# Relation rows put into PSUM ahead of the products or added by VectorE among the sort stages, and one addition a step in the later routing rounds

### What does this kernel compute?

```
# layer 0: per edge, the source row times the weights of the edge's type, plus the row of that type
S   = segment_sum(h[edge_src], edge_dst * 40 + edge_type)        # (6250, 40, 128)
agg = einsum('nrd,rdf->nf', S, relation_weights) + cnt @ rFeatures
h   = relu(agg * norm + (agg * norm) @ loop_weight)

# layer 3: eight capsules of 16 features, six rounds
xk = normalise(x.reshape(n, 8, 16)); z = xk[src]; u = xk
for _ in range(6):
    p   = softmax(sum(z * u[trg], axis=2), axis=1)
    agg = segment_sum((z * p[:, :, None]).reshape(-1, 128), trg)
    u   = normalise(agg.reshape(n, 8, 16) + xk)
```

### Which lines change?

In the first stage the three bf16 parts and their product go. The units from 26 on, up to a new end of the stretch, are divided: ScalarE copies the relation rows into PSUM for two units of three ahead of their product, which then accumulates onto them, and copies the unit out afterwards; VectorE adds the relation rows to the third as it reads it out, between sort passes, at places counted by the class `Pace` (a read-out for every 12 ticks, where an exchange counts 4). By the same count that stretch ends at unit 215 where it was 150, and the places of the 15 key transposes move. x is loaded in three parts of 8, 16 and 25 tiles, the first ahead of the edges; the relation rows come in five parts; and the transposes of x go between the first units. In the later rounds the four additions of a step become one over four neighbouring tiles: ScalarE clears two halves of PSUM in turn, TensorE accumulates each sum at a column read from a table into a register, and VectorE adds 512 columns, one place later in the step.

```diff
-            TOT, COL, PAST = 26, 28, 31
-            BACK = 150
-            TURNS = (65, 67, 74, 76, 83, 86, 93, 97, 104, 108, 115, 120, 127, 133, 140)
+            TOT, COL, PAST = 26, 28, 32
+            XA, XB = 8, 24
...
-            def biased(m):
-                return TOT <= m < BACK
+            class Pace:
+
+
+                EVERY = 12
+
+                def __init__(self):
+                    self.spent, self.next, self.turns = 0, TOT + 2 * UR, []
+
+                def due(self, ticks):
+                    self.spent += ticks
+                    if self.spent < self.EVERY:
+                        return None
+                    self.spent -= self.EVERY
+                    self.next += UR
+                    return self.next - UR
+
+                def turn(self):
+                    self.turns.append(self.next - UR + 2 + self.spent * UR // self.EVERY)
+                    return self.due(3)
+
+            EXCHANGE, NEGATE, READ, HALF_READ, TABLES = 4, 2, 5, 2, 8
...
+            TURNS, BACK = pace.turns, pace.next
+
+            def seeded(m):
+
+                return TOT <= m < BACK and m % UR != TOT % UR
...
+                    x_part(0, XA, 0)
                     sp.wait_ge(s_clear, 1)
                     edges_in(dst_e, dst_in, s_dst)
...
+                    read_out(TOT)
...
                     def exchange(bit, done=s_v):
                         a = halves(keys[now[0]][:], bit)
                         order(bit, a[:, :, 0, :], a[:, :, 1, :], done)
+                        spend(EXCHANGE)
...
                     for k in range(11, 18):
+                        turn_due()
                         dve.wait_ge(s_tu, 2 * (k - 11) + 1)
...
-                    for m in range(TOT, BACK):
+                    def seed(m):
+
+                        if m < TOT + UR:
+                            act.wait_ge(s_yv, m - UR + 1)
+                        g = m % UPT
+                        nc.scalar.activation(unit(m), rf_b[:, g * UW:(g + 1) * UW], ACT.Copy).then_inc(s_seed, 1)
+
+                    for g in range(UPT):
+                        act.wait_ge(s_rb[g], 16)
+                    seed(TOT + 1)
+                    seed(TOT + 2)
+                    for m in read_by_scalar:
                         act.wait_ge(s_y, m + 1)
                         if m >= YS:
                             act.wait_ge(s_yo[m % YS], 16 * (m // YS))
                         nc.scalar.activation(y_out[:, m % YS, :], unit(m), ACT.Copy).then_inc(s_ya, 1)
+                        if seeded(m + UR):
+                            act.wait_ge(s_ya, read_by_scalar.index(m) + 1)
+                            seed(m + UR)
...
                         t, g = divmod(m, UPT)
+                        if seeded(m):
+                            pe.wait_ge(s_seed, read_by_scalar.index(m) + 1)
                         if m < UPT:
                             pe.wait_ge(s_w[g], 16)
                         for h in range(2):
                             at, bank = g * UW + h * 512, m % UR * 2 + h
                             last = nc.tensor.matmul(ps[:, bank, :], x_t[:, t * P:(t + 1) * P], w0[:, at:at + 512],
-                                                    start=True, stop=not biased(m))
-                        if biased(m):
-                            for h in range(2):
-                                at, bank = g * UW + h * 512, m % UR * 2 + h
-                                last = nc.tensor.matmul(ps[:, bank, :], ones_k[:], rf_k[:, at:at + 512],
-                                                        start=False, stop=True)
+                                                    start=not seeded(m), stop=True, skip_group_check=seeded(m))
                         last.then_inc(s_y, 1)
...
-                            def add(r, g, a):
-                                if a == 0:
-                                    dve.wait_ge(s_sum, g + 1)
-                                if g or a:
-                                    dve.wait_ge(s_acc, g * OP + a)
-                                t = sums_of(r)[:, bass.ds(tiles[g % NO % 4 * OP + a], 1), :].rearrange("p t w -> p (t w)")
-                                v.tensor_tensor(t, ps[:, 4 + g % 2, a * D:(a + 1) * D], t, ALU.add)\
-                                 .then_inc(s_acc, 1)
+                            def add(r, g):
+                                dve.wait_ge(s_sum, g + 1)
+                                if g:
+                                    dve.wait_ge(s_acc, g)
+                                t = sums_of(r)[:, bass.ds(firsts[g % NO % 4], OP), :].rearrange("p t w -> p (t w)")
+                                v.tensor_tensor(t, ps[:, 4 + g % 2, :], t, ALU.add).then_inc(s_acc, 1)
...
+                            def clear(g):
+                                if g >= 2:
+                                    act.wait_ge(s_acc, g - 1)
+                                nc.scalar.activation(ps[:, 4 + g % 2, :], zero[:, 0:1].broadcast_to([P, OP * D]), ACT.Copy)\
+                                  .then_inc(s_zero, 1)
+
...
                                     hot(g)
+                                    clear(g)
...
                             def total(g):
                                 pe.wait_ge(s_msg, g + 1)
                                 pe.wait_ge(s_hot, g + 1)
-                                if g >= 2:
-                                    pe.wait_ge(s_acc, (g - 1) * OP)
+                                pe.wait_ge(s_zero, g + 1)
                                 for c in range(OC):
                                     last = nc.tensor.matmul(
-                                        ps[:, 4 + g % 2, c // 2 * D:(c // 2 + 1) * D], hots[:, g % WR, c, :],
-                                        msg[:, g % WR, c, :], start=c % 2 == 0, stop=c % 2 == 1)
+                                        ps[:, 4 + g % 2, bass.ds(cols[g % NO % 4 * OP + c // 2], D)], hots[:, g % WR, c, :],
+                                        msg[:, g % WR, c, :], start=False, stop=True, skip_group_check=True)
                                 last.then_inc(s_sum, 1)
```

More of the change, by code:

```diff
@@ L189, in gnn_resnorm_kernel @@
             pad_in = sb("pad_in", [P, NT, PS], fp32, ph)
[L190 to L193, removed]
             chunk_no = sb("chunk_no", [NT, NPAIR + 1], fp32, ph)
@@ L203, in gnn_resnorm_kernel @@
             pair_tmp = sb("pair_tmp", [1, NPAIR], fp32, ph)
-            rf_tab = nc.dram_tensor("rf_tab", [3, R * D], bf16, kind="Internal").ap()
             s_clear = sem("edge_arrays_cleared", ph)
@@ L214, in gnn_resnorm_kernel @@
             s_w = [sem(f"weights0_in_{g}", ph) for g in range(UPT)]
[L215 to L219, removed]
+            s_rb = [sem(f"relation_rows_spread_{g}", ph) for g in range(UPT)]
             s_dstf = sem("targets_as_floats", ph)
@@ L232, in gnn_resnorm_kernel @@
             s_ya = sem("y_copied_by_scalar", ph)
+            s_seed = sem("relation_rows_put_ahead", ph)
             s_yo = [sem(f"y_stored_{s}", ph) for s in range(YS)]
             y_view = y_tab.rearrange("(t p r) d -> t p (r d)", p=P, r=R)
-            def biased(m):
-                return TOT <= m < BACK
+            class Pace:
[13 more added lines that the diff above has]
+            EXCHANGE, NEGATE, READ, HALF_READ, TABLES = 4, 2, 5, 2, 8
+            pace = Pace()
+            for k in range(1, 18):
+                for bit in range(min(k, 10)):
+                    pace.due(EXCHANGE)
+                if k < 10:
+                    pace.due(NEGATE)
+                if k == 4:
+                    pace.due(TABLES)
+                if k >= 10:
+                    pace.turn()
+                if 10 <= k < 17:
+                    pace.due(READ)
+                    for bit in range(k - 9):
+                        pace.due(EXCHANGE)
+                    pace.turn()
+                    pace.due(HALF_READ)
+            TURNS, BACK = pace.turns, pace.next
+            def seeded(m):
+                return TOT <= m < BACK and m % UR != TOT % UR
+            read_by_scalar = [m for m in range(UNITS) if seeded(m)]
+            read_by_vector = [m for m in range(UNITS) if not seeded(m)]
             def wait_read_out(eng, m):
-                if biased(m):
-                    eng.wait_ge(s_ya, m - TOT + 1)
+                if seeded(m):
+                    eng.wait_ge(s_ya, read_by_scalar.index(m) + 1)
                 else:
-                    eng.wait_ge(s_yv, m + 1 if m < TOT else m - (BACK - TOT) + 1)
+                    eng.wait_ge(s_yv, read_by_vector.index(m) + 1)
             def unit(m):
@@ L258, in edges_in, with x_part, relation_rows @@
                               .then_inc(s_done, 16)
+                    def x_part(a, b, n):
+                        sp.dma_start(x_sb[:, a:b, :],
+                                     x_in[a * P:b * P, :].rearrange("(t p) d -> p t d", p=P)).then_inc(s_x[n], 16)
+                    def relation_rows(g):
```

(107 more changed lines are left out.)

### What does the profiler show before the change?

The page is one execution under the profiler, slowest core; times in us unless marked ns, Lnnn a source line. Parts: engine busy times, 40 slices in busy tenths (PEclk is TensorE's granted clock), DMA queues, the critical chain, the costliest instruction groups (busy, mean ns, idle before and its releaser), DMA issues. The chain is left out here.

```text
span 7890.7 us, 132621 instructions
## 1 busy us (share of the span) xinstructions
PE 5234.6 (66%) x35874; PEld 4539.1 (58%) x35874; DVE 5539.1 (70%) x13589; ACT 3188.4 (40%) x7134; POOL 5323.1 (67%) x4792
## 2 busy tenths in 40 slices
PE   8994444446777777333332255556698989989895
PEld 3343333334555556333332255556698989989895
DVE  7665555557888886444445555555798989989898
ACT  5302000005888873222221222222466656666564
POOL 0007777746777773777775477777587878878785
PEclk9995555557888878666666688766899999999998
DMA  6575555545555564333333344444676767767674
GB/s 239 204 280 131 131 146 131 130 83 145 138 139 138 137 130 67 88 81 81 79 81 52 95 129 128 130 130 126 155 222 187 222 186 222 222 187 222 188 221 130
DMA packets 954326, 1170.37 MB, mean 148 GB/s; under 512 B 261723, under 2 KB 825687, under 8 KB 953471
## 3 DMA queue, kind: packets, MB, share of 16 engines
q1 hardware_dynamic: 819378, 857.83, 35.7%
q0 software_dynamic: 129024, 301.43, 17.6%
q10 hardware_dynamic: 5200, 2.62, 0.1%
HBM read 894.88 MB, written 266.49 MB: 147 GB/s over the span
## 5 line engine op out<-in xcount | busy, mean ns | idle before, releaser
L568 POOL DMA_INDIRECT ring<-y_tab,y_row x880 | 844.6, 960 | 839.0 <-POOLq L104 570.8
L2590 PE MATMUL ps<-u,wide_r 128*128 x9280 | 1140.7, 277 | 129.2 <-issue 88.6
L2590 PEld LDWEIGHTS ps<-u,wide_r 128*128 128x128 f32 x9280 | 1092.2, 193 | 131.3 <-issue 131.3
L2602 PE MATMUL ps<-msg_r,hots_r 128*128 128x128 f32 x9280 | 1135.4, 275 | 21.3 <-POOL msg_r L2423 21.3
L2165 POOL DMA_INDIRECT z_r<-x_tab,src_row x880 | 856.5, 973 | 408.1 <-issue 267.9
L2423 POOL TENSOR_TENSOR msg_r<-zo_r,share_r 128x1024 f32<-128x1024 f32 x580 | 1122.8, 1936 | 12.0 <-DVE share_r L2475 9.1
L2602 PEld LDWEIGHTS ps<-msg_r,hots_r 128*128 128x128 f32 x9280 | 1082.6, 192 | 26.5 <-POOL msg_r L2423 25.2
L1367 POOL DMA_INDIRECT ring_e<-t_tab,src_p x928 | 889.0, 958 | 299.7 <-issue 277.4
L1784 POOL DMA_INDIRECT ring_e<-t_tab,src_row x880 | 840.0, 955 | 271.9 <-issue 267.9
L2431 POOL TENSOR_TENSOR prod_r<-prod_r 128x512 f32<-128x512 f32 x580 | 734.8, 1267 | 414.6 <-DVE prod_r L2453 413.6
L850 PE MATMUL ps<-ring,hots 128*128 128x129 f32 x1760 | 453.2, 438 | 677.6 <-issue 448.1
(11 more groups left out here) (322 smaller groups left out, 9115.2 us busy)
## 6 DMA issues: line engine op xcount, KB each, us to landing
zo_r<-zo_tab SPq DMA_DIRECT2D x2320, 192.0 KB, 2.8
y_tab<-y_out SPq DMA_DIRECT2D x250, 512.0 KB, 2.6
zo_tab<-z_r SPq DMA_DIRECT2D x110, 512.0 KB
hot_bytes_e<-hb_tab SPq DMA_DIRECT2D x464, 64.0 KB
dl_b<-dl_tab SPq DMA_DIRECT2D x220, 128.0 KB, 3.8
zo_tab<-hot_bytes SPq DMA_DIRECT2D x220, 128.0 KB
hb_tab<-hot_bytes SPq DMA_DIRECT2D x220, 128.0 KB
hot_bytes_e<-hb_tab SPq DMA_DIRECT2D x55, 512.0 KB
```

Source lines behind the costliest of these rows:

```text
L568: nc.gpsimd.indirect_dma_start(out=ring[:, s, c, 0:width], out_offset=None, in_=table, in_offset=bass.IndirectOffsetOnAxis(ap=rows[:, q * ...
L2590: last = nc.tensor.matmul(ps[:, 2 * (g % 2) + c // 4, c % 4 * D:(c % 4 + 1) * D], wide[:, g % WR, c, :], u[:, bass.ds(tiles[g % NO % 4 * O ...
L2602: last = nc.tensor.matmul(ps[:, 4 + g % 2, c // 2 * D:(c // 2 + 1) * D], hots[:, g % WR, c, :], msg[:, g % WR, c, :], start=c % 2 == 0, st ...
```

### How long did it take before?

| what | value |
|---|---|
| time, median of 3 runs | 7898.23 us (7896.95 to 7900.64) |
| profiled execution | 7892.49 us, span 7890.7 us |
| busy, share of the span | PE 66%, DVE 70%, ACT 40%, POOL 67% |
| first stage: first product at, first gather of the next stage at | 32.0 us, 574.68 us |
| later rounds: mean granted TensorE clock between their boundaries | 1.00 of full speed |

### What happened to the run time?

The edit saved 1.2% of the run time.

| | before | after |
|---|---|---|
| time, median of 4 runs each | 7899.43 us (7896.95 to 7901.82) | 7807.14 us (7802.71 to 7812.46) |
| ratio to before, 95% interval | | 0.9882 [0.9869, 0.9895] |
| span of the profiled execution | 7890.7 us | 7805.2 us |
| first product of unit 26 at | 79.0 us | 84.2 us |
| first gather of the y table at | 574.7 us | 495.3 us |

The kernel is 92 us faster. The traces put 79.4 us of it into the first stage and 15.9 us into the later rounds. The layers between, which nobody touched, are 9.9 us longer in this pair of traces. The two traces are only 85.5 us apart, since the profiled execution before took 7892.49 us, 7 us less than the median of its runs.

The account below looks back on a forecast made before the run. VectorE was to bound the first stage's sort: 78, 15, 345, 10, 35 units at 1.71 and 4 make about 512 us instead of 574, gaining 62. With TensorE-bound later rounds at zero: 7836 us, between 7806 and 7866.

Parts of the forecast that it names:

- the stretch: First stage, units 26 to 214: VectorE's sort and relation-row additions were to take about 345 us, TensorE alone 323 plus transposes.
- VectorE takes part of it back: First stage: at most about 98 us to win, but VectorE's sort and 63 units' additions (77 us) leave a gain of 62.
- the time to unit 26: First stage, its beginning: counting passes and their read-backs hold unit 26 back to about 78 us, as before.
- the tables: First stage, term of the sum after unit 26 is reached: 15 us.
- the list arithmetic: First stage, term of the sum following VectorE's sort: 10 us.
- the last units: First stage, end: 35 units at 1.71 us each.
- the drain: First stage, last term of the sum: 4 us.
- waits for turned keys: First stage, sort: VectorE waits 15 times for keys transposed by TensorE, about 4 us each before, shortened to 2.5 us.
- zero from the later rounds: Second stage: TensorE stays the limit at 3.57 us a step, so one addition for four gains zero.
- The relation product's share: First stage, TensorE: removing the extra product from 124 units gives at most 0.8 us each, about 98 us.
- The strongest way to end slower: Later rounds: the register column delays TensorE's issue by 0.15 us or more in 580 steps, 87 us, giving 7923 us.
- The start gave nothing: First stage, before unit 26: 49 counting passes of 1.15 us and their read-backs leave no gain.

### Why was the prediction right, and 30 us too small?

The change made the kernel 92 us faster (7899.43 to 7807.14 us); forecast was 62 us, 7836 us, with a range of 7806 to 7866. That the range holds the time is partly luck: its lower end is 1.1 us away, and two steps failed in the same direction, 17 us in the first stage and 14 to 16 us in the later rounds.

**Main cause.** TensorE bounds the first stage, before and after. Before the change, 124 of its 250 units carried a second product for the relation rows and came every 2.44 us instead of 1.71, which is about 91 us in all (0.73 us a unit). The change takes that product off TensorE, and it also arranges VectorE's work so that TensorE hardly waits for it: from 94 to 422 us its waits for other engines come to 0.2 us, and behind the sort it waits 2.4 us once. Both are needed. With only the product left out of the kernel before, the kernel came down by 47.8 us, mostly because TensorE then stood 37.6 us at the fixed places in its order where it transposes the keys, waiting for the sort. With the whole new first stage alone it came down by 77.5 us. How much of the 30 us between them is due to the new places of the transposes, and how much to VectorE's read-outs among the sort passes, was not measured apart. The later rounds alone gave 14.2 us.

**The step that failed: VectorE takes part of it back.** The prediction let VectorE set the pace of the stretch in which it sorts and reads out 63 units, at 345 us, and took 62 us as the result. The stretch took 326.5 us (94.6 to 421.1). Of the sum's terms, the time to unit 26 came out at 84.2 us (78 forecast), the tables 10.4 (15), the stretch 326.5 (345), the list arithmetic 11.9 (10), the last units 57.7 (60) and the drain 4.6 (4). The one large miss is the stretch, 18.5 us. Its forecast held 308 us of VectorE's work and 37.5 us of waits for turned keys (keys that TensorE had transposed), 2.5 us each. Measured were some 294 us of work with the small gaps in it, 16.7 us of waits over 14 turns, 1.2 us each, of which one set of eight transposes alone takes about 1.04, and 16.0 us of other waits, mostly at the read-outs, which the sum had at nothing. So VectorE waited 33 us in all, nearly as much as forecast, and the shorter waits for keys alone don't explain the miss. What failed is the path. The prediction had TensorE's own time as well, 323 us for units 26 to 214 plus the transposes, and passed over it because VectorE's was longer. TensorE's is what came: 342 us from its first product of unit 26 to that of unit 215. With half of VectorE's read-out work in the stretch taken away, 33.6 us, the first gather came only 1.9 us earlier. So TensorE, not VectorE, set the pace.

**Why the waits were so short.** Before, the waits for turned keys were 55 us over the same 14 turns, up to 8.1 us each, and the prediction carried a part of that over. In these runs such a wait was set by which engine reached the meeting place first. Before, TensorE was slowed by the extra product and came late, so VectorE waited. Without the product and with the old places, TensorE mostly came early: VectorE waited 20.0 us and TensorE 37.6, so most of the fall in VectorE's waits came with the product alone. With the whole new stage both come at about the same time, 16.7 and 0.2 us. With each transpose put one unit later in TensorE's order, VectorE waits 29.7 us for turned keys, but it has enough other waiting in the stretch to give up, so the first gather is only 2.6 us later. The old waits were thus no property of the sort to be scaled, but a result of the two orders.

**The second step that failed: zero from the later rounds.** The prediction took TensorE for the limit of every step and so gave the shorter additions no worth. That TensorE bounds a step in mid-round was right: it is busy 100 of 100 us there before and after, with VectorE down from 92% to 84% and ScalarE up from 64% to 81%. But a round has ends, where TensorE waits for other engines. Its waits in these rounds fell by 12.6 us, and the rounds by 15.9 (2217.5 to 2201.6), or 14.2 us of the kernel's time with the new later rounds alone. That VectorE's shorter work in a step is what shortened these waits is likely, but no run shows it apart. Of the 3.3 us between 15.9 and 12.6, 2.4 are busy time of TensorE (2276.1 to 2273.7 us): 100 us of mid-round hold 898 products after the change and held 895 to 898 before it.

**What held.** The relation product's share (0.8 us a unit forecast, 0.73 measured), the 1.71 us of a unit, the stores (310 GB/s and no limit), ScalarE's room for the copies ahead (with them all but left out, the time stayed within 2 us of the whole change when each is taken as its gain over the kernel before) and for the clearing (583 ns a step, 0.55 us was assumed). The strongest way to end slower, a delay in TensorE's issue by the column taken from a register, did not come: the sums keep 275 ns each.

**The start gave nothing, as said, and in fact cost 5.2 us.** Unit 26 begins at 84.2 us instead of 79.0 (82.6 to 85.0 in the other traces with the new first stage). It waits for ScalarE's 49 counting passes, which begin at 21.5 us instead of 10.6, after the weight loads that the same engine issues; issuing those five took until 20.1 us, where it took until 9.2. In the new order x and the relation rows are on the way at that time. Whether they are what holds up the issue wasn't tried.

**Not given back.** The layers between the two stages are 9.9 us longer in the first pair of traces. With the new first stage alone they took 5023.7 us, less than the 5029.2 of the kernel before, so this difference doesn't come from the new first stage.

### What carries over to other kernels?

A wait between two engines that meet at fixed places in their orders isn't a cost of the work: ask which engine comes first after the change, and size the wait by that, not by the old row. When work is taken off the engine that bounds a stage, the gain is only as large as the others let it run ahead; move their meeting places with it, as here, where the product alone gave 48 us and the product with new places and spread read-outs 78. In a loop with full use of one engine, look at the ends of its rounds before writing zero for relief of another.

### What did the runs show that I had not expected?

- Two engines can be matched within a few us over a stretch of 326 us by a count of ticks: TensorE waited 0.2 us for VectorE there, and VectorE about 33 us for TensorE and for its own results.
- An engine that issues loads ahead of its own work can start late because of the issue: the same five weight loads kept ScalarE from its first instruction until 20.2 us instead of 9.3.
- Engine time spared beside the bound came back as waiting almost in full: 33.6 us of VectorE gave 1.9 us, and 106 us of ScalarE gave nothing that can be measured.
- Standing idle cost TensorE more than the wait: with the product left out alone, its granted clock fell to 0.50 of full speed in a wait of 20.6 us, and the eight transposes behind it took 1.97 us instead of 1.09.
